# First Mamba layer, router and dispatch table with their operands in other roles on TensorE

**Profile.** How to read it: one execution, slowest core, us unless ns; L and a number is a source line. 1 busy time by engine, 2 the same in 40 slices (tenths; PEclk the granted TensorE clock), 3 DMA queues, 4 the chain that set the end, 5 groups by cost and what they waited for, 6 DMA issues and landing times.

```text
span 1101.5 us, 21812 instructions
## 1 busy us (share of the span) xinstructions
PE 977.9 (89%) x6053; PEld 827.7 (75%) x6054; DVE 634.6 (58%) x1846; ACT 410.6 (37%) x1115; POOL 482.1 (44%) x632
## 2 busy tenths in 40 slices
PE   4759667999997999999999999909859999999995
PEld 3755267999997999999999999808736666667663
DVE  5746483455553555555403445361288899999983
ACT  3325431444442443444434444443223333333331
POOL 1003132343443334454344444240057888888863
PEclk8657955999998999999999999959979999999998
DMA  5049511657676899976797766380000000000000
GB/s 176 1 146 332 176 77 40 209 175 206 184 204 196 246 296 280 299 228 186 205 282 212 215 186 183 80 210 2 2 0 10 15 14 14 14 19 14 14 20 19
DMA packets 126437, 148.41 MB, mean 135 GB/s; under 512 B 52460, under 2 KB 104504, under 8 KB 126264
## 3 DMA queue, kind: packets, MB, share of 16 engines
q1 hardware_dynamic: 112712, 128.85, 37.2%
q0 software_dynamic: 13680, 19.05, 8.9%
HBM read 120.23 MB, written 31.84 MB: 138 GB/s over the span
## 4 chain that ended last, share of the span: by engine, by line
PE 83%; DVE 8%; SPq 2%; ACT 2%; DMA 2%; POOL 2%; issue 1%; POOLq 0%; DVEq 0%; ACTq 0%
PE bank L940 22%; PE bank L950 21%; PE bank L1096 14%; PE bank L1122 8%; PE bank L922 3%; PE bank L1108 2%; DVE W L1197 2%; PE bank L1045 2%; PE bank L1034 2%; PE bank L970 1%; PE bank L830 1%; PE bank L865 1%; DVE stats L1249 1%; PE bank L886 1%; PE bank L1053 1%
## 5 line engine op out<-in xcount | busy, mean ns | idle before, releaser
L940 PEld LDWEIGHTS bank<-X,W 128*128 128x128 f32 x2272 | 267.6, 194 | 10.2 <-issue 6.7
L940 PE MATMUL bank<-X,W 128*128 128x128 f32 x2272 | 268.0, 277 | 6.3 <-DMA W<-in_L_ffn_w 6.3
L950 PE MATMUL bank<-W,X 128*128 x1136 | 257.1, 379 | 0.7 <-DVE X L1366 0.7
L950 PEld LDWEIGHTS bank<-W,X 128*128 128x128 f32 x1136 | 210.6, 190 | 26.5 <-issue 1.1
L486 POOL DMA_INDIRECT x_rows<-X,scatter_ids x71 | 115.5, 1627 | 257.3 <-DMA x_rows<-X,scatter_ids 106.5
L682 ACT ACTIVATE X<-bank,b1T 128x128 f32<-128x128 f32 x568 | 161.9, 368 | 104.2 <-PE bank L940 104.2
L1366 DVE TENSOR_TENSOR X<-bank,X 128x256 f32<-128x256 f32 x71 | 30.1, 425 | 267.5 <-PE bank L950 258.0
L1096 PE MATMUL bank<-W 128*128 128x352 f32 x512 | 159.3, 465 | 0.9 <-ACT W L740 0.9
L1355 DVE SCALAR_TENSOR_TENSOR W<-kac,W 128x64 f32<-128x64 f32 x511 | 146.1, 286 | 16.5
L1096 PEld LDWEIGHTS bank<-W 128*128 128x128 f32 x512 | 96.2, 193 | 50.0 <-issue 2.0
L695 ACT ACTIVATE X<-X 128x256 f32<-128x256 f32 x71 | 36.1, 509 | 205.0 <-DVE X L1366 205.0
(11 more groups left out here) (214 smaller groups left out, 1194.3 us busy)
## 6 DMA issues: line engine op xcount, KB each, us to landing
W<-in_L_ffn_w SPq DMA_DIRECT2D x79, 1024.0 KB, 5.5
x_rows<-X SPq DMA_DIRECT2D x16, 512.0 KB, 4.4
X<-in_L_attn_x SPq DMA_DIRECT2D x8, 512.0 KB, 6.8
t_rows<-k_rows SPq DMA_DIRECT2D x8, 512.0 KB
R<-t_rows SPq DMA_DIRECT2D x8, 512.0 KB, 9.3
X<-x_rows SPq DMA_DIRECT2D x8, 512.0 KB, 7.5
out<-X SPq DMA_DIRECT2D x32, 128.0 KB, 1.7
v_rows<-W SPq DMA_DIRECT2D x3, 1024.0 KB, 10.4
```

Of the source, the lines that this page charges most:

```text
L940: last = nc.tensor.matmul(bank(2 + 2 * k + hb)[:, P * q:P * q + P], w1_cur[k][:, kt, (4 * hb + q) * P:(4 * hb + q + 1) * P], xgT[k][:, kt, ...
L950: last = nc.tensor.matmul(bank(6)[:, 0:D], hT[k][:, q, :], W2[:, bass.ds(e * (HT * D) + q * D, D)], start=(q == 0), stop=(q == HT - 1))
```

**Timings so far.**

| | before |
|---|---|
| median of 3 runs | 1108.06 us (1105.36 to 1109.48) |
| profiled execution | 1103.21 us, span 1101.5 us |
| busy share of the span | PE 89%, PEld 75%, DVE 58%, ACT 37%, POOL 44% |
| granted TensorE clock, mean of the span | 0.918 of full |
| PE busy, us 20 to 60, 90 to 110, 130 to 150 | 30.17, 20.00, 4.05 us |

**Computes.**

```python
def _selective_ssm(x, conv_w, conv_b, Win, b_in, Wout, b_out, A_log):   # x: (4, 1024, 256)
    xc = depthwise_conv(x, conv_w, taps=4) + conv_b
    proj = xc @ Win + b_in                       # 256 -> 80
    delta = proj[..., :n]                        # n = 16
    B_in = proj[..., n:n + inner].reshape(bsz, seq_len, n, -1).mean(axis=-1)
    C = proj[..., n + inner:].reshape(bsz, seq_len, n, -1).mean(axis=-1)
    A = -jnp.exp(A_log)[None, None, :]
    dA = jax.nn.softplus(delta) * A
    A_bar = jnp.exp(dA)
    taylor = 1.0 + dA / 2.0 + dA * dA / 6.0
    B_bar = jnp.where(jnp.abs(A) < eps, taylor, (A_bar - 1.0) / A_safe) * B_in
    h = scan(h_t = A_bar_t * h_(t-1) + B_bar_t)  # along the sequence
    return C * h @ Wout + b_out

x = _layernorm(x + _selective_ssm(x, ...))
logits = x_flat @ gate_w.T + gate_b              # 8 experts
probs = jax.nn.softmax(logits, axis=-1)
topk_vals, topk_idx = jax.lax.top_k(probs, 2)
h = jax.nn.relu(x @ w1[e] + b1[e]);  y = h @ w2[e] + b2[e]     # e = each of the two experts
x = _layernorm(x + sum of gate * y)
x = _layernorm(x + long_convolution(x, companion_kernel(a, b, c)))
x = _layernorm(x + fp4_mlp(x, w_gate, w_up, w_down))
```

**Change tried.**

- The projection takes the weights (256 x 96, padded so that each of three kinds has 32 columns) as TensorE weights and streams 512 columns of activations; its result stands in the scan's layout, so the 24 transposes fall away, and the elementwise work of the gates runs on 128 x 1024 in two halves instead of 128 x 512.
- The output projection of four sequences is one block-diagonal product, 128 deep and 512 columns wide, for four tiles that stand at the same place of their sequences.
- The logits are summed before the LayerNorm: gate weights times x, streamed during the projection, plus a small product of output and gate weights times the scan's result. Mean and root are applied to the 8 values of a row afterwards.
- The table is built in groups of four one-hots; the 73-column side is the weight and the 128-column side is streamed, with one transpose at the end.
- The small loads are spread over two queues. The loads of the experts' w2 wait for the scan and the logits instead of the gates. The long convolution works in 4 batches of 8 pairs instead of 8 batches of 4, with one set of output banks instead of two, and its operators are moved in half as many DMAs of twice the size.

```diff
 UNITS = 2 * NT
-LO_BUFS = 32
-LO_OF = ("pool", "act", "dve", "dve", "pool", "act", "dve", "dve")
+HG = 4
+LO_GROUPS = 8
+LO_POOL = 4
 
 PAIRS = NK // 2
-QUAD = 4
+QUAD = 8
...
-            sp.wait_ge(s("abc_ready"), 3)
+            sp.wait_ge(s("scanC_ready"), 2)
+            sp.wait_ge(s("logits_x"), B)
...
-            for g in range(NT // 4):
-                sp.wait_ge(s("x1_ready"), g + 1)
-                sp.dma_start(x1_tiles[:, 4 * g:4 * g + 4, :], X[:, 4 * g:4 * g + 4, :]).then_inc(s("x1_stored"), 16)
-                sp.dma_start(x2_tiles[:, 4 * g:4 * g + 4, :], X[:, 4 * g:4 * g + 4, :]).then_inc(s("x1_stored"), 16)
+            for j in range(TB):
+                sp.wait_ge(s("x1_ready"), j + 1)
+                sp.dma_start(x1_steps[:, :, j, :], X4[:, :, j, :]).then_inc(s("x1_stored"), 16)
+                sp.dma_start(x2_steps[:, :, j, :], X4[:, :, j, :]).then_inc(s("x1_stored"), 16)
...
-                sp.dma_start(t_rows[:, 8 * n:8 * n + 8, :].rearrange("p h n -> h p n"),
-                             bass.AP(tensor=k_rows.tensor, offset=8 * n * 2 * P + P, ap=[[2 * P, 8], [-1, P], [1, P]])
+                sp.dma_start(t_rows[:, 2 * QUAD * n:2 * QUAD * (n + 1), :].rearrange("p h n -> h p n"),
+                             bass.AP(tensor=k_rows.tensor, offset=2 * QUAD * n * 2 * P + P, ap=[[2 * P, 2 * QUAD], [-1, P], [1, P]])
                              ).then_inc(s(f"t_stored{n}"), 16)
...
+            def rows_in(b, kind, row):
+                nc.scalar.activation(row[32 * b:32 * b + 2 * NS, :],
+                                     psum[1 + b % 2].rearrange("p a n -> p (a n)")[2 * NS * kind:2 * NS * (kind + 1), :],
+                                     ACT.Identity, bias=b_rows[2 * NS * kind:2 * NS * (kind + 1), kind:kind + 1]
+                                     ).then_inc(s("rows_in"), 1)
+
...
+                    nc.scalar.copy(b1T[:, :], bank(0)[:, 0:E * HT])
+                    nc.scalar.copy(woT.rearrange("p k n -> p (k n)"), bank(0)[:, E * HT:E * HT + 4 * NS]).then_inc(s("woT_ready"), 1)
+                act.wait_ge(s("proj_done"), b + 1)
+                rows_in(b, 0, rowD)
+                rows_in(b, 1, rowB)
+                if b < XC - 1:
+                    rows_in(b, 2, rowC)
+            halves = [slice(h * (L // 2), (h + 1) * (L // 2)) for h in range(2)]
+            for h, own in enumerate(halves):
+                act.wait_ge(s("soft_arg"), h + 1)
+                nc.scalar.activation(s_v[:, own], s_u[:, own], ACT.Exp).then_inc(s("act_step"), 1)
+            for h, own in enumerate(halves):
+                act.wait_ge(s("act_step"), h + 1)
+                nc.scalar.activation(s_u[:, own], s_v[:, own], ACT.Ln, bias=1.0).then_inc(s("soft_log"), 1)
+            for h, own in enumerate(halves):
+                act.wait_ge(s("soft_plus"), h + 1)
+                nc.scalar.activation(s_y[:, own], s_v[:, own], ACT.Square, bias=half3, scale=a_neg).then_inc(s("dA_square"), 1)
+                nc.scalar.activation(scanA[:, own], s_v[:, own], ACT.Exp, scale=a_neg).then_inc(s("Abar_ready"), 1)
+            act.wait_ge(s("woG_done"), 1)
...
+            for j in range(TB):
+                ln_apply(j, "ln1_root", "x1_ready", range(j, NT, TB))
+                if 1 <= j < 3:
+                    logits_out(j - 1)
...
+            for g in range(UNITS // HG):
+                act.wait_ge(s("hi_ready"), g + 1)
+                for i in range(2):
+                    nc.scalar.activation(hi_group[g][:, i, :, :], hi_group[g][:, i, :, :], ACT.Copy,
+                                         scale=r_tok[:, 2 * g + i:2 * g + i + 1]).then_inc(s("hot_ready"), 1)
 
...
+            def logits_in(b):
+                pe.wait_ge(s("xT_ready"), (b + 1) * (TB // 2))
+                pe.wait_ge(s("gwT_ready"), 1)
+                for h in range(2):
+                    for k in range(KT):
+                        last = nc.tensor.matmul(bank(6 + h)[32 * b:32 * b + 2 * NS, :], gwT[:, k, :],
+                                                xT[:, b, k, 1 + 512 * h:513 + 512 * h],
+                                                start=(k == 0), stop=False, skip_group_check=True)
...
             def project(b):
                 pe.wait_ge(s("convolved"), b + 1)
                 if b == 0:
-                    pe.wait_ge(s("w48_ready"), 1)
+                    pe.wait_ge(s("w96_ready"), 1)
...
+                    pe.wait_ge(s("rows_in"), 3 * (b - 1))
+                for h in range(2):
                     for k in range(KT):
-                        last = nc.tensor.matmul(bank(4 + b % 2)[:, PROJ * j:PROJ * (j + 1)],
-                                                xc[:, b % 2, k, P * j:P * (j + 1)], w48b[:, k, :],
+                        last = nc.tensor.matmul(psum[1 + b % 2][0:WIDE, h, :], w96[:, k, :], xc[:, b % XC, k, 512 * h:512 * h + 512],
                                                 start=(k == 0), stop=(k == KT - 1))
                 last.then_inc(s("proj_done"), 1)
 
...
+
+            def out_rows(j):
+                if j >= 2:
+                    pe.wait_ge(s("y1_read"), j - 1)
+                for h in range(2):
+                    last = nc.tensor.matmul(psum[j % 2][:, h, :], scanC[:, P * j:P * (j + 1)], woB[:, 512 * h:512 * h + 512],
+                                            start=True, stop=True)
+                last.then_inc(s("y1_done"), 1)
+
+            def logits_scan(h):
+                nc.tensor.matmul(bank(6 + h), woG, scanC[:, 512 * h:512 * h + 512], start=False, stop=True,
+                                 skip_group_check=True).then_inc(s("logits_y"), 1)
+
...
+            pe.wait_ge(s("rowC_in"), B - XC + 1)
+            pe.wait_ge(s("scanC_ready"), 1)
+            out_rows(0)
...
-            def gate_rows(g):
-                pe.wait_ge(s("x1_ready"), g + 1)
-                if g:
-                    pe.wait_ge(s("x1T_ready"), g)
-                for i in range(4):
-                    for k in range(KT):
-                        last = nc.tensor.transpose(psum[2][:, i // 2, 256 * (i % 2) + P * k:256 * (i % 2) + P * k + P],
-                                                   X[:, 4 * g + i, P * k:P * (k + 1)], ident[:, :])
...
-            def logits_back(g):
-                pe.wait_ge(s("lgT_ready"), g + 1)
-                for i in range(4):
-                    last = nc.tensor.transpose(bank(6)[:, E * (4 * g + i):E * (4 * g + i + 1)],
-                                               lgT[g % 2][0:E, P * i:P * (i + 1)], ident[0:E, 0:E])
-                last.then_inc(s("logits_done"), 1)
...
-            count = {"pool": 0, "act": 0, "dve": 0}
-            for u in range(UNITS):
-                lo = LO_OF[u % 8]
-                count[lo] += 1
-                if lo == "pool":
-                    pe.wait_ge(s("pool_lo"), count[lo])
-                elif lo == "act":
-                    pe.wait_ge(s("act_lo"), count[lo])
-                pe.wait_ge(s("hot_ready"), u + 1)
-                nc.tensor.matmul(bank(2)[:, 0:TAB], hot_lo[u % LO_BUFS], hot_hi[u], start=(u == 0), stop=(u == UNITS - 1)
-                                 ).then_inc(s("hot_used"), 1)
+            for g in range(UNITS // HG):
+                mine = g % LO_POOL == LO_POOL - 1
+                if not mine:
+                    pe.wait_ge(s("dve_lo"), g - g // LO_POOL + 1)
+                for u in range(HG):
+                    if mine:
+                        pe.wait_ge(s("pool_lo"), g // LO_POOL * HG + u + 1)
+                    if u % 2 == 0:
+                        pe.wait_ge(s("hot_ready"), 2 * g + u // 2 + 1)
+                    last = nc.tensor.matmul(bank(2)[0:TAB, 0:P], hi_group[g][:, u // 2, u % 2, :], lo_group[g % LO_GROUPS][:, u // 2, u % 2, :],
+                                            start=(g + u == 0), stop=(HG * g + u == UNITS - 1))
+                    last.then_inc(s("hot_used"), 1)
+            pe.wait_ge(s("places_in"), 1)
+            nc.tensor.transpose(bank(3)[:, 0:TAB], r_places, ident[0:TAB, 0:TAB]).then_inc(s("places_turned"), 1)
...
+                for q in range(QUAD):
                     for par in range(2):
                         h, xs = channels(n, q, par)
-                        nc.tensor.matmul(rows_out(n, par)[:, :, :, q, :], T0[:, h, :], xs,
-                                         start=(q == 0), stop=False, skip_group_check=True)
...
-                                ALU.mult).then_inc(s("scanC_ready"), 1)
-            dve.wait_ge(s("gwT_done"), 1)
-            V.tensor_copy(b1T[:, :], bank(7)[:, 0:E * HT])
-            V.tensor_copy(gwT.rearrange("p k n -> p (k n)"), bank(6)[:, 0:KT * E]).then_inc(s("gwT_ready"), 1)
-
-            def ln_var(g, done):
-                for j in range(4):
...
+            halves = [slice(h * (L // 2), (h + 1) * (L // 2)) for h in range(2)]
+            for h, own in enumerate(halves):
+                V.scalar_tensor_tensor(out=s_u[:, own], in0=rowD[:, own], scalar=-1.0, in1=rowD[:, own], op0=ALU.mult, op1=ALU.min
```

(198 more changed lines are left out.)

422 lines of the change are left out of this document (174 added, 248 removed).

**Effect.**

| | before | after |
|---|---|---|
| median | 1106.71 us (1103.94 to 1109.48, 4 runs) | 1079.4 us (1077.58 to 1079.77, 4 runs) |
| profiled execution, span | 1101.5 us | 1078.0 us |
| granted TensorE clock, mean | 0.918 | 0.934 |
| PE busy | 977.9 us | 942.1 us |

What follows compares the result with a forecast made beforehand. A chain of short waits ahead of the expert tiles, not TensorE's throughput, was taken to set the pace. Savings of 4 + 22 + 4 - 3 = 27 us gave 1080 us, between 1067 and 1092.

Steps and rivals of the forecast that it cites:

- The main step: From the scan's result through output, LayerNorm and logits: groups run at VectorE's pace, 32 us where 53.7 were taken.
- 4 us at projection and scan: Ahead of the scan's result: VectorE's 5.63 us wait and the gates' transposes go, result near 73 us instead of 76.85.
- 22 us at output and logits: After the scan: eight groups at 3.25 us plus 2 us to start, 2 for the last root, 2 for rescaling.
- 4 us at the table: Table products, 27.97 us before: full clock would make VectorE's building, about 19 us, the limit; 4 of possible 9 taken.
- 3 us given back: Losses: 2 us for larger operator DMAs meeting the experts' weight loads, 1 us at the long convolution's end.
- The 1 us expected at the convolution's end: End of the long convolution: a loss of 1 us because its last batch is twice as large.
- The way to the other side: Rows stored behind later w2 loads and doubled operator DMAs stalling expert tiles eat the gain: 1114 us; slower given 0.03.

**Why the prediction came out right, and which of its terms did not.**

Predicted were 1080 us; measured were 1079.4 us against 1106.71 us. The main step was right, the sizes less so: 4 us at projection and scan, 22 us at output and logits, 4 us at the table and 3 us given back stand against 5.6, 17.5, 5.9 and 5.6 us in the two traced executions. These come to 23.5 us (with 0.2 us in the router), not 27. The medians are 27.3 us apart because the traced execution before lay 3.5 us under its median. That the forecast met the time within 1 us is luck; that it met the range is not.

**Main cause: the logits left the path between the scan and the router.** The step was that this stretch falls from 53.7 to 32 us. To the router's first maximum it fell from 54.2 to 36.7 us, 17.5 us of the 23.5 us between the two traced executions. It was shown by an experiment: with the logits taken from the normalized rows again, and all else as changed, the stretch took 51.5 us and the kernel 1093.2 us, 13 us more by the ratios to the kernel before (0.985 against 0.9731). The block-diagonal output product without the new logits gave the remaining 2.7 us of the stretch; the new logits with the old output product were not run, so what the product adds beside them is not shown.

**The term of 22 us was 4.5 us too large.** The pace was right: 3.19 us a group, VectorE's own. But the sum had 2 us for the first product and no wait between groups. VectorE waited 3.34 us for the first output product, the matmuls that give a group its rows. Later TensorE stood 4.38 us until ScalarE had copied the logits, and then transposed them, so that VectorE waited 3.06 us for the sixth. Both products began at a granted clock of 0.50, 1.2 GHz, after TensorE had stood idle for 11.56 and 4.38 us. Behind the last group the root and GpSimd's constants took 2.77 us, and the rescaling of the logits 1.90 us, against 2 us each in the sum. Busy time by stretch of the kernel after (PE, PEld, DVE, ACT, POOL, then granted clock, DMA share, GB/s):

```profile
71.00:76.00 5.00, 5.00 (x6) 1.99 (x7) 1.63 (x3) 0.00 (x0) 0.00 (x0) 0.50 0.69 218
76.00:83.00 7.00, 7.00 (x17) 2.96 (x16) 6.79 (x23) 2.21 (x5) 2.98 (x6) 0.99 1.08 349
88.00:93.00 5.00, 4.38 (x12) 2.83 (x13) 2.52 (x10) 3.25 (x8) 2.49 (x6) 0.50 1.10 348
```

**Projection and scan: 4 us predicted, 5.6 us measured.** The 5.63 us wait between the second and third sequence's taps is gone and the taps start 0.85 us earlier; the last tap ends at 46.69 us instead of 52.70 us. The elementwise work on twice the columns gave 1.1 us back: 18.1 us from the last projection to the result, 17.0 us before. The last projection's matmuls were said to take about as long as before; they took 3.65 us at a granted clock of 1.00 instead of 7.07 us at 0.50, but began 2.8 us after the last tap, behind 3.62 us of streamed logits and a last wait of 0.35 us for ScalarE. What each of these is worth alone was not run.

**Table: 4 us predicted, 5.9 us measured.** The step was that streaming 128 columns might lift the clock and make VectorE the limit at 19 us. The clock did rise, from 0.50 throughout to 1.00 in the middle of the stretch. With 128 columns as weights and 73 streamed again, all else as changed, it stayed at 0.50, with PE busy 13.00 of 13 us behind the first 9 us: the products took 27.6 us, the stage 30.85 us instead of 25.0 us, and the kernel 1088.7 us. So the roles of the operands brought the clock up, and with it the stage's gain. The whole time rose by 11 us by the ratios, more than the stage; the difference lies in executions of which no trace was kept. The Trainium skill, "TensorE: Matmul & The Clock Gate", section on the HAM clock gate, says that "the default state is throttled, and activity releases the throttle"; the trace agrees where the clock rises, from 0.68 to 1.00, but with the roles put back the measurement differs from that sentence: 27.6 us of products without a gap left the clock at 0.50.

The limit behind the clock was not VectorE's time, which was also mis-sized: it had built its groups after 15.5 us, at 139.96 us. The products then waited 2.18 us for GpSimd's share, which ended at 143.3 us. Its sixteen one-hots, all L510 after and L496 before:

```profile
L510 POOL TENSOR_SCALAR W<-iota,R x16: 597/1012/4947, 124.5 to 142.7; 128x128 f32<-128x128 f32 x16
```

```profile
L496 POOL TENSOR_SCALAR W<-iota,R x16: 596/642/744, 147.7 to 161.5; 128x128 f32<-128x128 f32 x16
```

The numbers are shortest, median and longest in ns: one took up to 4947 ns where 744 ns was the longest before. Beside them VectorE now compares two tensors of SBUF per instruction, where it compared one tensor with a column before. The Trainium skill's page "SBUF — State Buffer", section "Who interferes with whom", says that such an operation contends with a GpSimd instruction that reads SBUF, over a shared port pair that is an exclusive lock. The trace agrees that GpSimd is held up while VectorE compares: its one-hots filled all of us 134 to 140 with three instructions, and once VectorE had stopped, six took 3.32 us. The longest hold, 4.9 us, spans several of VectorE's 0.46 and 0.68 us instructions. That the comparisons cause it is read from this timing; no run changed them alone. That GpSimd's share was the limit is shown: without it the products took 17.2 us instead of 21.0 us. The kernel's time stayed at 1080.0 us all the same. In its traced execution the scan's result was 1.8 us late, ahead of the altered code, and the rest of the 3.8 us did reach the end; why the median shows nothing is open.

**Given back: 3 us predicted, 5.6 us measured.** The step named larger operator transfers that meet the experts' weight loads, at 2 us. This term was too small. One tile lost 5.0 us: a weight load took 13.62 us to land, and tiles 31 and 32 lie 12.2 us apart instead of 7.24 us. A repetition of the changed kernel had the same step, 12.4 us. With transfers of 512 KB it vanished, leaving one of 8.3 us. But it was also absent with transfers of 1024 KB and the table's roles put back, where the expert tiles started 7.8 us later. The size decides where the rest is equal: at tile 30 the repetition led the kernel before by 25.7 us and the kernel with 512 KB by 25.8 us, and at the last tile by 20.5 and 25.8 us. So large transfers at this moment make the stall, and their size alone does not.

What the stall costs the whole kernel, beyond these 5.3 us at the last expert tile, is not shown. With 512 KB the kernel took 1074.8 us, ratio 0.9703, inside the interval of the kernel after; the repetition with 1024 KB took 1078.0 us, ratio 0.9681. Of the 5.5 us between the traced executions with 512 KB and of the kernel after, 1.6 us stand at the last expert tile, as another stall, at tile 19, was 2.4 us longer with 512 KB; the other 3.9 us arise behind the tiles. The 1 us expected at the convolution's end did not show; from the last tile to the quantized MLP it takes 96.0 us, before 96.4 us. The MLP's first products took 1.0 us longer, 7.20 instead of 6.22 us.

**The way to the other side did not come.** Rows stored behind later w2 loads were to delay the gather. The last store was issued at 112.9 us, the first gather at 149.4 us.

**What to carry to other kernels.**

A linear map of a normalized row can be summed ahead of the normalization and rescaled afterwards; here that took, for each group of four tiles, eight transposes, a product, four transposes back and two copies off the path ahead of a stage that TensorE fills. Which operand of a product is the weight is worth trying both ways where its row is full and its clock low. Before larger transfers are put between loads with a deadline, look at how late the next load may land. Compare stages as well as whole times, which lay between 1073.4 and 1084.0 us for one kernel, and compare whole times by ratios when the runs come from different chips.

**What the runs showed that was not expected.**

- A GpSimd one-hot of 0.64 us stretched to 4.95 us beside VectorE's two-tensor comparisons, in two executions alike (4947 and 4937 ns).
- The time behind the last expert tile came in two lengths, though the code there is the same. It was 392.0 to 393.9 us in the four traced executions that stalled at tile 31 (the changed kernel twice, all one-hots by VectorE, logits from normalized rows) and 388.1 to 388.6 us in the three that did not (512 KB pieces, roles put back, both). Some 2.4 us of it are two groups of products at the start of the long convolution: 2.82 and 2.40 us at a granted clock of 0.50 in the changed kernel, 1.54 and 1.32 us at 1.00 with small pieces. Why it goes with the stall is open.
- Both kernels with 128 columns as weights ran in two lengths: three executions took 1076.9 to 1078.5 us at a mean granted clock of 0.931 to 0.932, eight took 1085.5 to 1091.0 us at 0.923 to 0.930. Both profiled executions were short ones, so where the long ones lose their time is not in a trace of this study.
